# A convolution's kernel row made as a column of another product, one channel earlier, with the row loads issued by GpSimd

**Trace summary.** One profiled execution on the slowest core, in us unless ns is written; L12 is line 12 of the kernel. 1 busy time (PEld: TensorE's weight loads), 2 busy tenths in 40 slices (PEclk: granted clock), 3 DMA queues, 4 the chain that ended last, 5 costly groups with the idle time before them and its releaser, 6 DMA issues.

```text
span 2277.6 us, 62956 instructions
## 1 busy us (share of the span) xinstructions
PE 2141.6 (94%) x15101; PEld 1885.9 (83%) x15101; DVE 1596.3 (70%) x3359; ACT 1437.4 (63%) x4107; POOL 1314.7 (58%) x2115
## 2 busy tenths in 40 slices
PE   5877778999999999999999999899999999999999
PEld 2222226988889999998989889799999999999999
DVE  4999303777777777777777768577777777777776
ACT  4556556777767777777777777455555555555555
POOL 0995504877778878887888777333333333333330
PEclk9999998999999999999999999999999999999999
DMA  8999999999999999999999999888888888999887
GB/s 313 420 419 387 407 375 334 336 326 326 323 320 341 336 334 340 337 340 330 336 327 337 323 326 327 246 253 269 272 273 263 277 269 260 271 272 268 275 264 230
DMA packets 347685, 716.28 MB, mean 314 GB/s; under 512 B 41602, under 2 KB 172932, under 8 KB 347652
## 3 DMA queue, kind: packets, MB, share of 16 engines
q1 hardware_dynamic: 282116, 480.99, 67.8%
q10 hardware_dynamic: 55296, 201.35, 22.5%
q0 software_dynamic: 10240, 33.56, 3.8%
HBM read 395.92 MB, written 319.82 MB: 314 GB/s over the span
## 4 chain that ended last, share of the span: by engine, by line
PE 49%; DMA 28%; SPq 8%; issue 5%; ACT 4%; ACTq 3%; DVE 2%; DVEq 0%
DMA out<-decay 17%; PE bank L926 10%; PE bank L927 10%; PE bank L928 10%; PE bank L971 6%; SPq L341 5%; PE bank L963 5%; PE bank L908 4%; DMA row_x<-in_x 4%; DMA decay<-x_scratch 4%; PE bank L895 3%; ACTq L545 2%; DMA toep<-k_scratch 2%; DVE decay L829 2%; DMA x_scratch<-row_y 1%
## 5 line engine op out<-in xcount | busy, mean ns | idle before, releaser
L817 DVE TENSOR_TENSOR u_lo<-bank,u_hi 128x512 fp32r<-128x512 f32 x512 | 354.2, 692 | 201.7 <-ACT u_hi L621 198.7
L562 ACT ACTIVATE row_y<-bank 128x512 f32<-128x512 f32 x512 | 301.7, 589 | 216.1 <-PE bank L928 115.2
L829 DVE COPY_PREDICATED decay<-mask,bank 128x512 f32<-128x512 uint8 x512 | 379.2, 741 | 44.6 <-PE bank L928 36.4
L971 PE MATMUL bank<-toep,u_odd 128*128 128x128 f32 x2048 | 393.5, 274 | 0.0
L926 PE MATMUL bank<-t_hi,u_hi 128*128 128x256 f32 x1024 | 354.9, 347 | 16.3 <-DMA toep<-k_scratch 16.3
L509 POOL TENSOR_TENSOR x_lo<-row_x,x_hi 128x256 fp32r<-128x256 f32 x496 | 361.7, 760 | 0.0
L478 POOL COPY par<-table 128x71 f32 (+1 forms) x256 | 72.1, 282 | 491.0 <-DVE e_lo L812 489.8
L481 POOL TENSOR_TENSOR outer<-par 128x256 f32<-128x256 f32 x512 | 335.8, 676 | 21.1
L895 PE MATMUL bank<-row_x,w_sel 128*128 128x512 f32 x528 | 263.2, 625 | 87.2 <-DMA row_x<-in_x 52.0
L823 DVE TENSOR_TENSOR s_lo<-state,s_hi 128x128 fp32r<-128x128 f32 x768 | 295.1, 384 | 52.2 <-ACT s_hi L633 51.1
L971 PEld LDWEIGHTS bank<-toep,u_odd 128*128 128x128 f32 x2048 | 313.8, 189 | 0.0
(11 more groups left out here) (141 smaller groups left out, 5314.5 us busy)
## 6 DMA issues: line engine op xcount, KB each, us to landing
row_x<-in_x SPq DMA_DIRECT2D x256, 512.0 KB, 7.5
x_scratch<-row_y ACTq DMA_DIRECT2D x256, 512.0 KB, 7.1
decay<-x_scratch SPq DMA_DIRECT2D x256, 512.0 KB, 6.0
out<-decay SPq DMA_DIRECT2D x256, 256.0 KB, 5.5
out<-decay ACTq DMA_DIRECT2D x128, 512.0 KB, 5.6
t_hi<-k_scratch SPq DMA_DIRECT2D x256, 128.0 KB, 4.8
t_lo<-k_scratch SPq DMA_DIRECT2D x256, 128.0 KB, 4.5
b_scratch<-b_mat POOLq DMA_DIRECT2D x128, 256.0 KB, 5.7
```

The source lines that it names most:

```text
L817: v.tensor_tensor(u_lo[j % 2][:, blocks, :], t_bank[q][:, :].rearrange("s (k b) -> s k b", b=B), u_hi[j % 2][:, blocks, :].bitcast(fp32), ...
L829: v.copy_predicated(tile[j][:, cols], mask[:, seg * SEG + q * BANK:seg * SEG + (q + 1) * BANK], y_bank[q][:, :]).then_inc(y_taken, 1)
L971: mm(y[:, P:CHUNK], u_odd[i][:, c, :], toep[j][:, P - 1::-1], start=False, stop=True, skip_group_check=True)
```

**Old kernel.**

| what | before |
| --- | --- |
| median of 3 runs | 2273.15 us (2263.75 to 2276.22) |
| the profiled execution, its own time | 2279.22 us |
| its span in the profile | 2277.6 us |
| TensorE busy | 2141.6 us (94%) |
| VectorE busy | 1596.3 us (70%) |
| ScalarE busy | 1437.4 us (63%) |
| GpSimd busy | 1314.7 us (58%) |
| 420 to 1000 us: TensorE busy, granted clock | 572.36 of 580 us, 1.00 |
| 420 to 1000 us: GpSimd busy | 464.55 of 580 us |
| 420 to 1000 us: DMA share, rate | 0.99, 332 GB/s |
| 700 to 1300 us: DMA rate | 335 GB/s mean, slices of 303 to 348 |
| 1400 to 2277 us: DMA share, rate | 0.87, 265 GB/s |

**Reference program.**

```python
# x: (B=128, H=128, T=2048) float32; weights (16, 128, 128); condition, length: (128,)
x = x + einsum('bct,bcd->bdt', x, weights[condition])          # a product per row of the batch
mask = arange(T) < length[:, None]
u = x * mask[:, None, :]
# A = -exp(log_A_real) + 1j*A_imag, dt = exp(log_dt), Cs = C*(exp(dt*A) - 1)/A, 64 modes a channel
k[h, l] = 2 * Re(sum_n Cs[h, n] * exp(dt[h]*A[h, n]*l))         # a kernel of 2048 steps a channel
y = causal_convolution(u, k) + u * D[:, None]                   # by FFT in the reference
out = x + y * mask[:, None, :]
```

**Modification.** The 128 lower values of k and the 128 upper ones become the 129th column of B's two products: the coefficients stand as one more column of `m_mat`. VectorE adds the D term and lays the two columns into a matrix of 48 columns (16 copies of low, high and zero), TensorE turns that matrix with a transpose, and VectorE splits the turned rows into halves, from which they are stored as before. B and k are made four channels ahead in place of three. SyncE loads the Toeplitz matrix ahead of x1 and stores the kernel row earlier in its turn. GpSimd issues the loads of the second half's rows at the end of its turn, in place of SyncE. Two more channels are made between the rows of the first stage.

```diff
-                split_mm(k_part, ck[j][:, 0:1].to_broadcast([P, P]), ck[j][:, 1:2].to_broadcast([P, P]), e_hi[j][:, :], e_lo[j][:, :], start=True, stop=True)
                 for p in range(2):
-                    ins = mm(b_part[:, p, :], e_mat[j][:, p * P:(p + 1) * P], m_mat[i][:, :], start=True, stop=True)
+                    ins = mm(gen_part[:, p, :], e_mat[j][:, p * P:(p + 1) * P], m_mat[i][:, :], start=True, stop=True)
                 ins.then_inc(gen_made, 1)
+
+            def turn_k(k, j):
+
+                pe.wait_ge(k_kept, k + 1)
+                pe.wait_ge(b_ready, k + 1)
+                nc.tensor.transpose(gen_bank[:, BANK - P:BANK].bitcast(fp32r), k_cols_r[:, :], eye_r[:, :]).then_inc(k_turned, 1)
...
-                        if c == 2 and third and third[0] == 0:
-                            make_mats(k + 3, j3)
+                        if c == 2 and fourth and fourth[0] == 0:
+                            make_mats(k + 4, j)
                         if c - 1 >= 1 - seg:
                             from_state(seg, k, j, c - 1)
+                        if c == 0 and third and third[0] == 0:
+                            turn_k(k + 3, j3)
...
             def keep_k(k, j):
-                i = j % 2
-                dve.wait_ge(gen_made, k + 1)
+                dve.wait_ge(b_half, k + 1)
...
+                columns = k_cols[:, 0:KCOPIES].rearrange("p (s n) -> p s n", n=KROW // P)
+                v.tensor_tensor(columns[:, :, 0:2], k_part.unsqueeze(1).to_broadcast([P, COPIES, 2]),
+                                par[j][:, COL_DP:COL_DP + 2].unsqueeze(1).to_broadcast([P, COPIES, 2]), ALU.add).then_inc(k_kept, 1)
+
+            def split_k(k, j):
+                i, row = j % 2, k_rows[j % 2]
+                dve.wait_ge(k_turned, k + 1)
...
+                v.tensor_copy(row[:, 1, :].bitcast(fp32r), k_turn).then_inc(k_half, 1)
+                v.tensor_copy(row[:, 0, :], k_turn)
                 dve.wait_ge(k_half, k + 1)
-                v.tensor_tensor(row[:, 2, 0:CHUNK].bitcast(fp32r), row[:, 0, 0:CHUNK], row[:, 1, 0:CHUNK], ALU.subtract).then_inc(k_ready, 1)
+                v.tensor_tensor(row[:, 2, :].bitcast(fp32r), k_turn, row[:, 1, :], ALU.subtract).then_inc(k_ready, 1)
...
-                    load_x1(then[0], k + 2, j2, then[2])
                     if after[0] == 0:
                         load_toeplitz(0, k + 1, j1, after[2])
                     if then[0] == 1:
                         load_toeplitz(1, k + 2, j2, then[2])
                     if not (isinstance(k, int) and k == 0):
                         store_x2_half(k - 1, j3, 1)
-                    if with_rows and not (isinstance(g, int) and k + 3 >= B - AHEAD):
-                        load_row(k + ROWS_FIRST + 3, j3, 1, k + AHEAD + 3)
+                    load_x1(then[0], k + 2, j2, then[2])
+                    if third[0] == 0:
+                        store_kernel(k + 3, j3)
...
+            def load_row(m, j):
+
+                pool.wait_ge(row_made, m * NQ + (ROWS_FIRST - SLOTS + 1) * NQ)
+                pool.dma_start(row_x[j][:, :], x[bass.ds(m + AHEAD, 1), :, SEG:2 * SEG].rearrange("a c t -> (a c) t")).then_inc(row_loaded[j], 16)
...
-                    store_b(g * SLOTS + (j - 2), (j + 2) % SLOTS)
-                    make_e(0, g * SLOTS + j, j)
+                    store_b(g * SLOTS + (j - 1), (j + 3) % SLOTS)
                     if with_rows or j < 3:
+                        make_e(0, g * SLOTS + (j + 1), (j + 1) % SLOTS)
                         split_row(g * SLOTS + (j - 3), (j + 1) % SLOTS)
+                    if with_rows or j < 1:
+                        load_row(g * SLOTS + (j - 1), (j + 3) % SLOTS)
...
-            row_groups(pe, rows, None, turn_parameters, None, None, lambda: make_mats(0, 0), lambda: make_mats(1, 1))
-            make_mats(2, 2)
+            def more_matrices(k):
+                pe.wait_ge(eye_made, 1)
+                pe.wait_ge(pad_zeroed, 1)
+                turn_k(k - 1, k - 1)
+                make_mats(k, k)
+
+            row_groups(pe, rows, None, turn_parameters, None, None, lambda: make_mats(0, 0), lambda: more_matrices(1),
+                       lambda: more_matrices(2), lambda: more_matrices(3))
```

More of the change, by code:

```diff
@@ L43 @@
 ROWS_FIRST = B + AHEAD
-SETUP = 2, 4, 19, 20, 28, 29
+SETUP = 2, 4, 19, 20, 28, 29, 30, 31
 ROW_GROUPS = (B - AHEAD) // SLOTS
@@ L49 @@
 KROW = P + CHUNK
+KCOPIES = COPIES * KROW // P
 ROUND = 12582912.0
@@ L62 @@
 COL_M, COL_R, COL_DP = NTRIG, NTRIG + 2, NTRIG + 4
-NCOL = NTRIG + 5
+NCOL = NTRIG + 6
 HS = 16
@@ L75, in s4d_program @@
     x1_dram = [nc.dram_tensor(f"x1_scratch{i}", (B, H * SEG + PAD), fp32, kind="Internal").ap() for i in range(NSEG)]
-    k_dram = nc.dram_tensor("k_scratch", (H, COPIES, 3 * KROW), fp32, kind="Internal").ap()
+    k_dram = nc.dram_tensor("k_scratch", (H, 3, KCOPIES, P), fp32, kind="Internal").ap()
     b_dram = nc.dram_tensor("b_scratch", (H, P, 4 * P), fp32, kind="Internal").ap()
@@ L90, in s4d_program @@
         tile_r = [views.enter_context(nc.sbuf_tensor(f"tile_r{i}", [P, SEG], fp32r)) for i in range(SLOTS)]
+        k_cols_r = views.enter_context(nc.sbuf_tensor("k_cols_r", [P, P], fp32r))
         views.close()
@@ L94, in s4d_program @@
         tile = [decay_cols[:, i * SEG:(i + 1) * SEG] for i in range(SLOTS)]
+        k_cols = decay_cols[:, SLOTS * SEG:SLOTS * SEG + P]
         row_x = [sb(f"row_x{i}", [P, SEG]) for i in range(SLOTS)]
@@ L120, in s4d_program @@
         halves = sb("halves", [P, N])
-        m_mat = [sb(f"m_mat{i}", [P, P]) for i in range(2)]
+        m_mat = [sb(f"m_mat{i}", [P, P + 1]) for i in range(2)]
         r_mat = [sb(f"r_mat{i}", [P, P]) for i in range(SLOTS)]
-        ck_all = sb("ck_all", [P, H, 2], fp32r)
-        ck = [sb(f"ck{i}", [P, 2], fp32r) for i in range(SLOTS)]
+        ck_all = sb("ck_all", [P, H])
         b_mat = [sb(f"b_mat{i}", [P, 2, 2, P], fp32r) for i in range(SLOTS)]
         b_hi, b_lo = [b[:, 0, :, :] for b in b_mat], [b[:, 1, :, :] for b in b_mat]
-        k_rows = [sb(f"k_rows{i}", [COPIES, 3, KROW]) for i in range(2)]
+        k_rows = [sb(f"k_rows{i}", [KCOPIES, 3, P]) for i in range(2)]
         toep = [sb(f"toep{i}", [P, P]) for i in range(SLOTS)]
@@ L166, in s4d_program @@
         y_bank, t_bank, s_bank, gen_bank, row_bank = bank[0:2], bank[2:4], bank[4:6], bank[6], bank[7]
-        b_part = gen_bank[:, 0:CHUNK].rearrange("p (a n) -> p a n", a=2)
-        k_part = gen_bank[:, CHUNK:2 * CHUNK]
+        gen_part = gen_bank[:, 0:2 * (P + 1)].rearrange("p (a n) -> p a n", a=2)
+        b_part, k_part = gen_part[:, :, 0:P], gen_part[:, :, P]
+        k_turn = gen_bank[0:KCOPIES, BANK - P:BANK]
         consts_in = sem("consts_in")
-        pads_zeroed = sem("pads_zeroed")
+        pad_zeroed = sem("pad_zeroed")
         x_loaded = [sem(f"x_loaded{i}") for i in range(SLOTS)]
+        row_loaded = [sem(f"row_loaded{i}") for i in range(SLOTS)]
         w_in = sem("w_in")
@@ L198, in s4d_program @@
         e_ready = sem("e_ready")
-        mats_ready = sem("mats_ready")
+        m_ready = sem("m_ready")
+        r_ready = sem("r_ready")
         gen_made = sem("gen_made")
@@ L206, in s4d_program @@
         e_split = sem("e_split")
-        k_made = sem("k_made")
+        k_kept = sem("k_kept")
+        k_turned = sem("k_turned")
         k_half = sem("k_half")
         k_ready = sem("k_ready")
-        ck_split = sem("ck_split")
         halves_made = sem("halves_made")
@@ L284, in splits_before @@
             return k * (NCH - 1) if seg == 0 else k * NCH - H
-        def mats_before(seg, k):
-            return k * 2 if seg == 0 else k + H
         def e_before(seg, k):
@@ L330, in store_kernel @@
                 sp.wait_ge(k_ready, k + 1)
-                sp.dma_start(k_dram[bass.ds(k, 1), :, :].rearrange("a s w -> (a s) w"), k_rows[i][:, :, :].rearrange("s n w -> s (n w)")).then_inc(k_stored[i], 16)
+                sp.dma_start(k_dram[bass.ds(k, 1), :, :, :].rearrange("a n s w -> (a s) n w"), k_rows[i][:, :, :]).then_inc(k_stored[i], 16)
             def load_toeplitz(seg, k, j, gd):
@@ L337, in load_toeplitz @@
                     sp.wait_ge(y_made, k * NQ - 3 * NQ)
-                row = k_dram[bass.ds(k - seg * H, 1), 0:1, 0:1]
+                row = k_dram[bass.ds(k - seg * H, 1), 0:1, 0:1, 0:1]
                 for n, dst, first in ((1, t_hi[j][:, :].bitcast(fp32), 0), (2, t_lo[j][:, :].bitcast(fp32), 0), (0, toep[j][:, :], P)):
-                    skewed = bass.AP(row.tensor, row.offset + (n * KROW + first), [[3 * KROW + P // COPIES, COPIES], [1, P // COPIES], [1, CHUNK - first]])
+                    skewed = bass.AP(row.tensor, row.offset + (n * KCOPIES * P + first), [[KROW + P // COPIES, COPIES], [1, P // COPIES], [1, CHUNK - first]])
                     sp.dma_start(dst, skewed).then_inc(toep_loaded[j], 16)
@@ L362, in _ @@
             rows(0, 0)
-            with sp.Fori(1, SETUP[-1] + 1) as g:
+            with sp.Fori(1, SETUP[-1]) as g:
```

(136 more changed lines are left out.)

**Estimate beforehand.** TensorE was taken to bound the first half's channels: 33 us off for its shorter turn, some 8 us for moved loads, less 8 us for DMA waits, giving 2240 us, range 2212 to 2268.

**After the run.** Change in run time: -1.1%.

The changed kernel took 2251.0 us (median of 4 runs, 2248.34 to 2253.07) against 2274.68 us before (4 runs on the same chip): ratio 0.9893, 95% interval 0.9865 to 0.9922. Beside the last experiments it ran once more, on another chip: 0.9874 (0.9831 to 0.9918).

A forecast was written before the change was run, and what follows sets the result against it.

The forecast's parts named there:

- The matmul term: TensorE, first-half channels: three 256-column matmuls less, one transpose more; net 0.27 us a channel, 33 us over 124 channels.
- TensorE sets the pace: From about 400 to 1435 us, 128 channels of the first half: TensorE alone holds the chain, 8.34 us a channel.
- small bonus of 8 us: Toeplitz loads asked for before x1's wait, kernel row stored earlier: some 8 us back of TensorE's 15.0 us of waits.
- The DMA's share: DMA 99% busy at about 335 GB/s; shorter channels ask 3% more a second; 8 us off the gain as waits.
- The way to a slower end: GpSimd's row-load issue, 0.58 us; if three times as long, its turn passes the channel by about 0.2 us, end near 2300.
- two more channels made between the first stage's rows: Rows before the channels, bound by DMA: no gain there, and two more k chains may cost a few us.

The follow-up runs named there:

- the last experiments: The k column alone with SyncE's store issued ahead of the Toeplitz loads, 0.9932 of before; the changed kernel with row loads on SyncE again, 1.0323.

**Why the time was forecast rightly and its mechanism only in part.**

**The main cause.** The kernel gained 1.1% (2274.68 to 2251.0 us) because TensorE's turn for a channel became 0.26 us shorter and, in the same change, a second round was taken off the path: SyncE loads a channel's input, x1, into a buffer whose old content must first have been stored, and waits for that store to land. Between 500 and 1400 us such landings were 30.3% of the chain of waits before and none of it after. Neither part does it alone. With k made as a column of B's products and the loads where they were, the time was 0.9979 of before (0.9946 to 1.0013); with the loads moved and k made as before, 1.0156. These two ran on a slower chip, on which the whole change wasn't run, and in the second the store of the kernel row stayed where it was. On chips as fast as the first, one of the two moves of loads taken back from the changed kernel makes it slower than before: 1.0326 with x1's load ahead of the Toeplitz loads again, 1.0323 with the row loads on SyncE again.

**The matmul term was right.** The forecast had TensorE 0.27 us shorter in each channel, for three matmuls less and one transpose more. Undisturbed channels went from 8.34 to 8.08 us, 0.26 us.

**"TensorE sets the pace" was the step that failed.** The forecast took it for the whole stage of the channels and read it from 902.60 to 910.94 us, a stretch in which the chain does run over TensorE alone. Between 1218 and 1280 us of the same kernel the chain has no TensorE in it: SyncE issues x1's load, three Toeplitz loads and a store, and x1's next load waits until that store has landed, 8.4 to 9.6 us a round. With two paces so close, a shorter turn of one engine by itself gains little or nothing, and that is what k as a column alone measured. Issuing the store ahead of the three Toeplitz loads, with nothing else changed, shortens this round; with it the k column went to 0.9932 of before (0.9901 to 0.9964). That was another chip, and the two intervals overlap, but the traces tell the two apart: the store's landing is 46.6% of the chain between 500 and 1400 us with the k column alone, and under 1% with the store issued earlier. The Trainium skill, page "DMA: Bandwidth & Descriptors", section "Two DMAs through the same engine are not ordered", says that a transfer's data has landed once its completion semaphore has had the full increment. The trace agrees as far as it goes: in that round x1's load came behind a wait of 5.3 to 6.5 us for the landing of `out`'s store.

**The moves of the loads (Toeplitz ahead of x1, rows by GpSimd) were taken for a small bonus of 8 us; they were a condition.** The forecast saw the Toeplitz loads' 15.0 us of waits end. They did, and 16.3 us of waits for x1's load took their place (500 to 1400 us). What the moves really did is keep SyncE's chains near the new 8.08 us in most channels.

**The DMA's share was the right worry, with too small a term.** The forecast took 8 us off the gain for transfers that come back as waits, and gave 8 us for the moves. Measured, the stage of the channels got 20.6 us shorter where 0.26 us in 123 channels would be 32 us, so 11 us were lost. Between 500 and 1400 us the mean spacing of the channels' transposes fell from 8.52 to 8.28 us, nearly all of the 0.26; most of the loss therefore lies at the ends of the stage. Between 360 and 480 us TensorE's waits grew from 7.2 to 13.0 us, of which 5.7 for x1's loads and 4.9 in one wait for ScalarE. With half of B, the matrix that GpSimd stores for the last stage, not stored (128 KB less in each channel), TensorE's waits for x1 fell from 16.3 to 1.0 us and the stage by another 27.2 us (one run): with SyncE's order unchanged, the time of the transfers is what keeps the changed kernel from 8.08 us in every channel.

**The way to a slower end did not come.** GpSimd's issue of a row load takes 582 ns, as the other issue on that engine did, and its waits for B fell from 130.5 to 38.9 us, so its longer turn fits. The working of that way was off: an issue three times as long is 1.74 us, against 1.2 us to spare 0.5 us past the turn and not 0.2, which over 124 channels would be an end near 2340 us and not 2300. The few us that two more channels made between the first stage's rows might cost did not show either: GpSimd's first split of a row starts at 369.1 us, against 369.6 before.

**Why the time was near all the same.** 2251.0 us lies 11 us from the forecast of 2240 us. In the profiled executions 20.6 us came from the stage of the channels and 6.5 us from the last stage, of which the forecast had nothing: there ScalarE's halving of the edge states, once in each channel, ran from first to last in 812.0 us before and 805.5 after, and in 806.6 us when the changed kernel ran again. That much of the nearness is luck. Spread may make these 6.5 us, but the new k may have a part: that stage reads its Toeplitz matrices from another layout of k in memory. The four other runs with the new k and all of B took 806.1, 807.7, 809.5 and, on the slower chip, 816.0 us there, against 823.6 us for the loads moved with k as before on that slower chip. No run takes the two apart.

**What to carry to other kernels.**

Look for a second round of about the same length before you cut the one in front of you: follow the chain of waits in several stretches of a stage, not in one. A buffer's load that waits for the store of what it replaces makes a round of its own with everything that the same queue issues in between; put a turn of work between the two, or issue the store early. Parts of a change that look like side matters can be what lets the main part count, so weigh them together.

**What the runs showed of the hardware that was not expected.**

A load of 512 KB that SyncE issued right behind another of 512 KB landed in 7.7 us in the median, and in 6.1 us when GpSimd issued the other, at 313 and 341 GB/s: the kernel with the higher rate had the faster landing. The Trainium skill, page "DMA: Bandwidth & Descriptors", section "Queues, rings and completion order", says that on each DMA engine a queue's descriptors are consumed in the order of their ring, and that the engine takes turns between queues; the two landings agree with it, though no run isolates it. ScalarE's stores of 512 KB (`x_scratch`), on a queue of their own, took 7.7 us beside the first and 5.5 us beside the second, which that order doesn't explain.

The chips differ: the kernel before took 2273.57 and 2271.78 us on two of them and 2326.68 us on a third. What makes the third slower, the runs don't show.
